# A two-layer graph network for 128 graphs: stages spread over eleven slots, and a new order of work on every engine

## The chip, the cores and the metric

The kernel runs on one core of a Trainium2 chip. The metric is the device time of the program in microseconds. The core has TensorE (PE, the matrix engine), VectorE (DVE), ScalarE (ACT), GpSimd (POOL) and SyncE (SP, which here only issues DMAs), each with its own queue that it works through strictly in order. What an engine needs from another it awaits on a semaphore.

## What is computed

For each of 128 graphs with 128 nodes of 512 features there is a layer of attention over the nodes and then a graph attention layer, each on the normalized and rectified input and with a residual:

```python
# --- layer 0 ---
h = jnp.maximum(_layernorm(x), 0.0)
q, k, v = proj(h, Wq, bq), proj(h, Wk, bk), proj(h, Wv, bv)      # 8 heads of 64
scores = einsum('bhqd,bhkd->bhqk', q, k) * SCALE * (adj + adj)
x = x + (softmax(scores) @ v) @ Wo.T + bo
# --- layer 1 ---
h = jnp.maximum(_layernorm(x), 0.0)
Wh = h @ W
e = leaky_relu(Wh @ a[:512] + (Wh @ a[512:]).T, 0.2)
attention = softmax(where(adj > 0.5, e, -9e15), axis=1)
x = x + elu(attention @ Wh)
```

## The kernel before

Every product in float32 is made of three products in float16: each factor is split into a high and a low part (`split_product`, L515). So each intermediate result is evacuated from PSUM twice or more: ScalarE writes its high part, VectorE or GpSimd subtracts that and writes the low one.

The kernel is a pipeline written out by hand. Time is cut into slots `t`. In slot `t` each engine calls its stages one after another in its own function `slot(t)`, and each stage works on a graph `u` at a fixed distance from `t`: the first norm on `t + 4`, the values on `t + 2`, the scores on `t`, context and output projection on `t - 1`, the product with W1 and the edges on `t - 3`, the attention's output on `t - 4`, the store on `t - 5`. Slots -4 to 5 and the last ones are unrolled, those between run in a hardware loop of four slots a turn (`Counts.run`), 28 turns. The projections for q and k are made for two graphs at once, k in even slots and q in odd ones, in two halves, qk_a and qk_b.

The order of the calls in each `slot(t)` is the order of the queue, and nothing else sets it. TensorE's is: qk_a, scores, qk_b, values, context, W1 (`wh_product`), output (`o_product`), the attention's output (`h_product`), edges.

The eight banks of PSUM are: two for the scores, one each for qk_a and qk_b, `ps_v` shared by values and edges, `ps_wh`, `ps_o`, and `ps_d`, shared by context and attention's output. The names in the profile: `ps_ctx_hout` is `ps_d`, `ps_v_edge` is `ps_v`, `ps_whh` is `ps_wh`; `h` and `h_parts` stand for both norms, `x` for x2, `wh` for wh1 and wh2, the products of Wh with the halves of `a` (`times_a`). `barred` (L1002) is the mask of the pairs without an edge, made for slot `t` and used in the edges. `exp_h` is the exponential of the attention's output, to which VectorE adds x2 (L1068) and GpSimd the rectified part (L477). `rstd` is made by GpSimd as a power, L421 for the first norm and L468 for the second.

Of the kernel before, what the change touches and what calls it, by code (L numbers as in the profile page):

```python
# [34 lines left out]
FIRST_SLOT, LOOP_SLOT = -4, 6  # L35


def preln_gnn_two_layers(nc, x, adj, WkT, WvT, WqT, WoT, W1, bias_columns, bo, a, out):
# [8 lines left out]
    loops = (B - 7 - LOOP_SLOT) // TURNS  # L47
    AFTER = LOOP_SLOT + loops * TURNS
    LAST = B + 5

    ctx = ExitStack()
    with ctx:
# [74 lines left out]
        exp_h = sb("exp_h", [P, E])  # L127
# [159 lines left out]
        def _(sp):  # L287
# [12 lines left out]
            sp.dma_start(x_norm[:, 2], x[2]).then_inc(x_norm_in[2], 16)  # L300
# [13 lines left out]
            def probs_split(t):  # L314
                u = t - 1
# [4 lines left out]
            def turn_probs(t):  # L320
                u = t - 1
# [4 lines left out]
            def load_x_norm(t):  # L326
                u = t + 7
# [5 lines left out]
            def h2_split(t):  # L333
                u = t - 2
# [4 lines left out]
            def turn_h2(t):  # L339
                u = t - 2  # L340
# [5 lines left out]
            def load_adj(t):  # L346
                u = t + 2
# [5 lines left out]
            def load_x_res(t):  # L353
                u = t + 2
# [5 lines left out]
            def store_y(t):  # L360
                u = t - 5
# [6 lines left out]
            def h1_split(t):  # L368
                u = t + 4
# [4 lines left out]
            def turn_h1(t):  # L374
                u = t + 4
# [6 lines left out]
            def slot(t):  # L382
                probs_split(t)
                load_x_norm(t)
                turn_probs(t)
                h2_split(t)
                load_adj(t)
                turn_h2(t)
                store_y(t)
                h1_split(t)  # L390
                load_x_res(t)
                turn_h1(t)
# [6 lines left out]
        def _(pool):  # L399
# [3 lines left out]
            pool.wait_ge(ident_made, 2)  # L403
            nc.gpsimd.affine_select(out=ident[:], in_=ident[:], compare_op=ALU.not_equal, fill=1.0, base=0,
                                    pattern=[[-1, P]], channel_multiplier=1).then_inc(ident_made, 1)
            pool.wait_ge(ident_made, 3)
# [8 lines left out]
            def rstd_1(t):  # L415
                u = t + 4
# [6 lines left out]
            def x_and_bias(t):  # L423
                u = t - 1
# [15 lines left out]
            def probs_over_sum(t):  # L440
                u = t
                if has(u):
                    pool.wait_ge(inv_scaled, n(u + 1))
                    for heads in HALVES:
                        nc.gpsimd.tensor_tensor(probs[:, u % 2, heads], probs[:, u % 2, heads],  # L445
                                                row_inv_scaled[:, u % 2, heads].unsqueeze(2)
# [47 lines left out]
        def _(pe):  # L494
# [52 lines left out]
            def scores(t):  # L547
                if has(t):
# [3 lines left out]
                    if t >= 1:  # L552
                        pe.wait_ge(scores_masked, n(t))
# [580 lines left out]
```

## Time and profile before

| | us |
|---|---|
| median of 3 runs | 2326.33 (2323.57 to 2328.03) |
| the profiled execution | 2324.02 |
| its span, first to last instruction | 2322.1 |
| TensorE, VectorE, ScalarE, GpSimd busy | 2080.5, 1698.8, 1629.6, 1413.5 |
| mean granted clock of TensorE | 0.99 of full speed |

Busy time is the union of an engine's instructions. A matmul's end is modelled, so that its length holds the time until its result is there, while the next one has begun; how long a stage takes is read from the start of its first matmul to the start of the next stage's. The kernel is uniform over most of its span, so one turn of the loop stands for 28.

### The profile page before, as it was taken

What the parts mean: (1) busy time and instruction counts of PE and PEld (TensorE: products, weight loads), DVE (VectorE), ACT (ScalarE), POOL (GpSimd) and SP (SyncE); (2) the same over time, 40 slices, a digit from 0 to 9 for tenths busy, and PEclk for the clock granted to TensorE, in tenths of its full rate; (3) what the DMA queues carried; (4) which work ended last, traced back from release to release, by engine and by line L of the source; (5) the groups of instructions that cost most, each with busy time, mean ns of one, the idle gap of its engine ahead of it and who ended that gap; (6) DMA issues with size and microseconds to landing.
All of it is one profiled execution on the core that took longest, in us unless ns stands there. A gap on an engine that the chain in (4) does not pass through costs nothing.

```text
span 2322.1 us, 53980 instructions
## 1 busy us (share of the span) xinstructions
PE 2080.5 (90%) x17551; PEld 1249.3 (54%) x17551; DVE 1698.8 (73%) x4152; ACT 1629.6 (70%) x4491; POOL 1413.5 (61%) x1416
## 2 busy tenths in 40 slices
PE   4999999999999999999999999999999999999985
PEld 3555555555555555555555555555555555555552
DVE  6677777777777777777777777777777777777774
ACT  3677777767777767777777777777777777677774
POOL 1556666666666666666666666666666666666663
PEclk9999999999999999999999999999999999999997
DMA  5455454444444444444444444444444444444432
GB/s 171 91 109 113 103 112 108 107 110 110 107 104 111 113 98 113 113 102 112 108 107 111 109 107 103 111 113 99 112 113 102 112 109 107 112 109 108 100 86 59
DMA packets 611640, 249.90 MB, mean 108 GB/s; under 512 B 545040, under 2 KB 561424, under 8 KB 610960
## 3 DMA queue, kind: packets, MB, share of 16 engines
q1 hardware_dynamic: 611600, 249.39, 46.4%
q8 instruction: 22, 0.36, 0.1%
q14 instruction: 18, 0.15, 0.0%
HBM read 81.53 MB, written 33.55 MB: 50 GB/s over the span
## 4 chain that ended last, share of the span: by engine, by line
DVE 37%; ACT 19%; issue 17%; POOL 13%; PE 11%; DVEq 1%; DMA 1%; ACTq 0%; POOLq 0%; SPq 0%
DVE scrap L936 5%; DVE h_parts L895 5%; ACT probs L736 4%; ACT qk L683 4%; ACT h L718 3%; ACT h L779 3%; POOL rstd L421 3%; PE ps_o L519 3%; POOL rstd L468 3%; DVE stats L959 3%; POOL p_parts L459 3%; POOL probs L445 3%; DVE x L1057 3%; DVE qk_hi L905 3%; PE ps_o L522 2%
## 5 line engine op out<-in xcount | busy, mean ns | idle before, releaser
L413 POOL TENSOR_TENSOR qk_lo<-qk,qk_hi 128x512 f16<-128x512 f32 x256 | 311.0, 1234 | 365.9 <-DVE qk_hi L905 365.9
L736 ACT ACTIVATE probs<-probs,neg_max 128x128 f32<-128x128 f32 x1024 | 395.4, 397 | 0.8 <-DVE neg_max L952 0.8
L421 POOL TENSOR_TENSOR rstd<-var_eps,minus_half 128x1 f32<-128x1 f32 x128 | 70.1, 548 | 449.5 <-DVE var_eps L911 449.5
L519 PE MATMUL ps_o<-woT_lo,ctxT_hi 128*128 128x512 f16 x512 | 195.7, 382 | 141.1 <-DVE ctxT_lo L897 141.1
L459 POOL TENSOR_TENSOR p_parts<-probs,p_parts 128x512 f16<-128x512 f32 x256 | 290.9, 1156 | 0.1
L779 ACT ACTIVATE h<-x,shift,rstd 128x512 f32<-128x512 f32 x128 | 104.2, 814 | 240.3 <-DVE shift L919 240.3
L445 POOL TENSOR_TENSOR probs<-probs,row_inv_scaled 128x512 f32<-128x512 f32 x256 | 260.3, 1036 | 3.2 <-DVE row_inv_scaled L1011 3.2
L761 ACT ACTIVATE p_parts<-probs 128x512 f16<-128x512 f32 x256 | 161.3, 630 | 124.9 <-POOL probs L445 124.8
L718 ACT ACTIVATE h<-x_norm,shift,rstd 128x512 f32<-128x512 f32 x128 | 104.2, 814 | 173.1 <-DVE shift L919 173.1
L981 DVE SCALAR_TENSOR_TENSOR leaky<-ps_v_edge,edge_relu 128x128 f32<-128x128 f32 x128 | 37.3, 292 | 236.6 <-ACT edge_relu L694 236.6
L736 ACT ACTIVATION_READ_ACCUMULATOR probs<-probs,neg_max 128x1 f32 x1024 | 202.1, 197 | 0.0
L519 PE MATMUL ps_whh<-w1T_lo,h2T 128*128 128x512 f16 x512 | 198.5, 388 | 3.0 <-DVE wh_lo L897 3.0
L520 PE MATMUL ps_whh<-w1T_hi,h2T 128*128 128x512 f16 x512 | 197.1, 385 | 0.0
L936 DVE CUSTOM_DVE_ANT_0 scrap<-ps_whh,a_row,undo 128x512 f32<-128x512 f32 x256 | 189.0, 738 | 7.8 <-ACT wh_hi L752 7.7
L520 PE MATMUL ps_o<-woT_hi,ctxT_lo 128*128 128x512 f16 x512 | 194.6, 380 | 0.0
L519 PE MATMUL ps_v_edge<-wvT_lo,h1T 128*128 128x512 f16 x512 | 193.6, 378 | 0.6
L520 PE MATMUL ps_v_edge<-wvT_hi,h1T 128*128 128x512 f16 x512 | 193.8, 378 | 0.0
L895 DVE TENSOR_TENSOR h_parts<-h,h_parts 128x512 f16<-128x512 f32 x256 | 176.2, 688 | 17.3 <-ACT h_parts L723 6.2
L519 PEld LDWEIGHTS ps_o<-woT_lo,ctxT_hi 128*128 128x128 f16 x512 | 49.9, 97 | 246.5 <-DVE ctxT_lo L897 153.2
L947 DVE SCALAR_TENSOR_TENSOR probs<-ps_scores,undo,adj_sb 128x512 f32<-128x512 f32 x256 | 179.8, 744 | 0.8 <-PE ps_scores L561 0.8
L919 DVE TENSOR_SCALAR shift<-mean_var,rstd 128x1 f32<-128x1 f32 x256 | 54.7, 214 | 164.2 <-POOL rstd L421 96.4
L477 POOL TENSOR_TENSOR y<-exp_h,relu_h 128x512 f32<-128x512 f32 x128 | 161.9, 1265 | 11.7 <-DVE exp_h L1068 11.7
(131 smaller groups left out, 6420.6 us busy)
## 6 DMA issues: line engine op xcount, KB each, us to landing
x_norm<-in_x SPq DMA_DIRECT2D x128, 256.0 KB, 2.9
x_res<-in_x SPq DMA_DIRECT2D x128, 256.0 KB, 2.9
out<-y SPq DMA_DIRECT2D x128, 256.0 KB, 2.2
adj_sb<-in_adj SPq DMA_DIRECT2D x128, 64.0 KB, 1.8
h1T<-h_parts SPq DMA_TRANSPOSE x128, 3.4
pT<-p_parts SPq DMA_TRANSPOSE x128, 4.5
h2T<-h_parts SPq DMA_TRANSPOSE x128, 3.1
w_raw<-in_WkT SPq DMA_DIRECT2D x1, 1024.0 KB, 5.2
```

Of the source, the lines that this page charges most:

```text
L413: nc.gpsimd.tensor_tensor(qk_lo[at], qk[:, f0:f0 + 2], qk_hi[at], ALU.subtract).then_inc(done, 1)
L445: nc.gpsimd.tensor_tensor(probs[:, u % 2, heads], probs[:, u % 2, heads], row_inv_scaled[:, u % 2, heads].unsqueeze(2) .to_broadcast([P, H ...
L459: nc.gpsimd.tensor_tensor(p_parts[:, 1, heads], probs[:, u % 2, heads], p_parts[:, 0, heads], ALU.subtract).then_inc(p_lo_made, 1)
L477: nc.gpsimd.tensor_tensor(y[:, u % 2], exp_h[:], relu_h[:], ALU.add).then_inc(y_made, 1)
L519: pe.matmul(dst, a_hi(c), b_lo(c), start=(c == 0), stop=False)
L520: pe.matmul(dst, a_lo(c), b_hi(c), start=False, stop=False)
L718: nc.scalar.activation(h1[:], x_norm[:, u % TURNS], ACT.Relu, bias=shift[:, 0:1], scale=rstd[:, 0:1]).then_inc(h1_made, 1)
L736: ins = nc.scalar.activation(probs[:, u % 2, h], probs[:, u % 2, h], ACT.Exp, bias=neg_max[:, u % 2, h:h + 1], accum_out=row_sum[:, u % 2, ...
L779: nc.scalar.activation(h2[:], x2[:, u % TURNS], ACT.Relu, bias=shift[:, 1:2], scale=rstd[:, 1:2]).then_inc(h2_made, 1)
L895: nc.vector.tensor_tensor(dst, src, hi, ALU.subtract).then_inc(done, 1)
L936: nc.vector.tensor_tensor_reduce(out=scrap[:], in0=ps_wh[:], in1=a_row[:, half], scale=(undo[:, 3:4], undo[:, 6:7])[half], scalar=0.0, op0 ...
L947: ins = nc.vector.scalar_tensor_tensor(out=probs[:, u % 2, j * 4:(j + 1) * 4], in0=ps_s[:, j * E:(j + 1) * E].rearrange("p (h s) -> p h s" ...
```

## The change

The pipeline has eleven slots for a graph instead of ten. Slots now run from -5, the loop begins with slot 8 (28 turns as before), and the last slot is B + 5. The stages take their graph as an argument, so that `slot(t)` shows the distances. Context and output projection work on `t - 2` instead of `t - 1`, the edges on `t - 4` instead of `t - 3`, the attention's output on `t - 5` instead of `t - 4`, the store on `t - 6`; VectorE and GpSimd begin the first norm at `t + 5`, and its ScalarE part stays at `t + 4`.

All five engines get a new order. Some stages are cut in two, so that something can stand between the halves: norm and high part, masking and row maxima, edges and their maximum, residual and statistics, rectified and exponential part, and GpSimd's two multiplications by the inverse sum.

Some instructions change too. VectorE's casts that make `qk_hi` become `tensor_tensor(..., qk, qk, max)`; `att_norm` and `row_inv_scaled` are made by `tensor_tensor` with a broadcast operand instead of `tensor_scalar`. The exponential of the attention's output is written into its PSUM bank in place, and VectorE's sum reads it there. There are new waits: `barred` for the edges of the graph four slots back, `wh_product` for `wh2_made`, the high parts of attention and Wh for the attention's output before; context waits for `elu_x_made`.

```diff
-FIRST_SLOT, LOOP_SLOT = -4, 6
+FIRST_SLOT, LOOP_SLOT = -5, 8
-    loops = (B - 7 - LOOP_SLOT) // TURNS
+    loops = (B - 8 - LOOP_SLOT) // TURNS
-    LAST = B + 5
+    LAST = B + 6
+                h1_split(t + 4)
+                load_adj(t + 2)
+                turn_h1(t + 4)
+                store_y(t - 6)
+                probs_split(t - 1)
+                load_x_norm(t + 7)
+                turn_probs(t - 1)
+                h2_split(t - 2)
+                load_x_res(t + 1)
+                turn_h2(t - 2)
...
+                probs_over_sum(t - 1, 1)
+                probs_low(t - 1, 0)
+                x_and_bias(t - 1)
+                rstd_1(t + 5)
+                att_low(t - 5)
+                probs_low(t - 1, 1)
+                rstd_2(t - 2)
+                qk_low_b(t)
+                probs_over_sum(t, 0)
                 qk_low_a(t)
+                result(t - 5)
...
                 pair_turned(t)
                 project_qk(t, 0, qk_a_psum, qk_a_made)
+                context(t - 2, h_of=t - 6)
                 scores(t)
+                edges(t - 4, values_of=t + 1)
                 project_qk(t, 2, qk_b_psum, qk_b_made)
-                values(t)
-                context(t)
-                wh_product(t)
-                o_product(t)
-                h_product(t)
-                edges(t)
+                o_product(t - 2)
+                wh_product(t - 3)
+                h_product(t - 5, context_of=t - 2)
+                values(t + 2, edges_of=t - 4)
...
+                att_high(t - 5)
+                norm_1(t + 4)
+                context_high(t - 2)
+                edges_relu(t - 4)
+                probs_high(t - 1, 1)
+                norm_1_high(t + 4)
                 evacuate_qk(t, 0, qk_a_psum, qk_a_lo_made, qk_a_made)
                 evacuate_qk(t, 2, qk_b_psum, qk_b_lo_made, qk_b_made)
                 scores_exp(t)
+                wh_high(t - 3)
+                h_relu(t - 5)
+                h_exp(t - 5)
+                edges_exp(t - 4)
+                values_high(t + 2)
+                norm_2(t - 2)
+                norm_2_high(t - 2)
                 probs_high(t, 0)
...
-                    nc.scalar.activation(exp_h[:], ps_d[:], ACT.Exp, scale=undo[:, 4:5]).then_inc(exp_h_made, 1)
+                    nc.scalar.activation(ps_d[:], ps_d[:], ACT.Exp, scale=undo[:, 4:5]).then_inc(exp_h_made, 1)
...
-                    nc.vector.tensor_copy(qk_hi[:, pair_buf(t), t % 2, f0:f0 + 2], qk[:, f0:f0 + 2]).then_inc(done, 1)
+                    nc.vector.tensor_tensor(qk_hi[:, pair_buf(t), t % 2, f0:f0 + 2], qk[:, f0:f0 + 2], qk[:, f0:f0 + 2],
+                                            ALU.max).then_inc(done, 1)
...
+                    if u >= TURNS:
+                        dve.wait_ge(edge_psum, n(u - TURNS + 1))
                     nc.vector.tensor_scalar(barred[:, u % TURNS], adj_sb[:, u % TURNS], 0.5, None, ALU.is_le)\
...
-                    nc.vector.tensor_scalar(att_norm[:], att[:], att_stat[:, 3:4], None, ALU.mult)\
+                    nc.vector.tensor_tensor(att_norm[:], att[:], att_stat[:, 3:4].to_broadcast([P, S]), ALU.mult)\
...
-                    nc.vector.scalar_tensor_tensor(out=exp_h[:], in0=exp_h[:], scalar=1.0, in1=x2[:, u % TURNS],
+                    nc.vector.scalar_tensor_tensor(out=elu_x[:], in0=ps_d[:], scalar=1.0, in1=x2[:, u % TURNS],
```

VectorE's new `slot(t)` is shown by the order of its queue. First, as it stood before, in a slot of the loop, around the place where it makes the context's low part:

```order
291 L947 SCALAR_TENSOR_TENSOR probs<-ps_scores,undo,adj_sb 128x512 x2
292 L952 TENSOR_REDUCE neg_max<-probs 128x8
293 L1002 TENSOR_SCALAR barred<-adj_sb 128x128
294 L895 TENSOR_TENSOR h_parts<-h,h_parts 128x512
295 L905 CAST qk_hi<-qk 128x512 x2
296 L897 SCALAR_TENSOR_TENSOR ctxT_lo<-ps_ctx_hout,ctxT_hi 128x512
297 L1025 RECIPROCAL att_stat<-att_stat 128x1
```

And in the changed kernel at the same place:

```order
322 L887 SCALAR_TENSOR_TENSOR wh_lo<-ps_whh,wh_hi 128x512
323 L992 TENSOR_SCALAR barred<-adj_sb 128x128
324 L887 SCALAR_TENSOR_TENSOR ctxT_lo<-ps_ctx_hout,ctxT_hi 128x512
325 L933 REGISTER_ALU
326 L936 SCALAR_TENSOR_TENSOR probs<-ps_scores,undo,adj_sb 128x512 x2
327 L969 SCALAR_TENSOR_TENSOR leaky<-ps_v_edge,edge_relu 128x128
328 L944 TENSOR_REDUCE neg_max<-probs 128x8
```

The low part of the context has moved from behind the scores' mask, the maxima and the high parts of q and k to a place ahead of them, directly behind `barred`.

TensorE's queue before, at the end of a slot, from the last matmuls of the output projection over the attention's output and the edges to the next slot's qk_a:

```order
748 L522 MATMUL ps_o<-woT_hi,ctxT_hi 128x512 x4
749 L519 MATMUL ps_ctx_hout<-wh_lo,att_hi 128x512
750 L520 MATMUL ps_ctx_hout<-wh_hi,att_lo 128x512
751 L522 MATMUL ps_ctx_hout<-wh_hi,att_hi 128x512
752 L639 REGISTER_ALU
753 L641 REGISTER_ALU
754 L645 MATMUL ps_v_edge<-ident,wh 128x128
755 L647 MATMUL ps_v_edge<-bar,barred 128x128
756 L519 MATMUL ps_qk_a<-h1T,wqT_hi 128x256
```

In the changed kernel, from the last matmuls of the product with W1 over the attention's output to the values, which end the slot:

```order
798 L508 MATMUL ps_whh<-w1T_hi,h2T 128x512 x4
799 L505 MATMUL ps_ctx_hout<-wh_lo,att_hi 128x512
800 L506 MATMUL ps_ctx_hout<-wh_hi,att_lo 128x512
801 L508 MATMUL ps_ctx_hout<-wh_hi,att_hi 128x512
802 L505 MATMUL ps_v_edge<-wvT_lo,h1T 128x512
```

The edges have left the end of the slot for a place between the scores and the second half of qk, and the values stand where they stood.

## Rows read from the trace of the kernel before

**Rows 1.** Waits of TensorE over the span: line, releaser: us, times, longest.

```profile
PE ps_o L519 <- DVE ctxT_lo L897: 141.1, 122, 3.0
...
PE ps_qk_a L519 <- issue: 13.2, 28, 4.4
```

**Rows 2.** Stretches: length, then PE, PEld, DVE, ACT, POOL busy, clock, DMA.

```profile
1211.76:1281.96 70.20, 64.43 (x549) 38.71 (x548) 52.10 (x129) 50.47 (x142) 44.14 (x44) 1.00 0.46 108
2175.64:2192.91 17.27, 16.10 (x138) 9.68 (x137) 12.79 (x33) 12.59 (x36) 11.09 (x11) 1.00 0.44 96
2225.49:2241.32 15.83, 15.83 (x144) 9.77 (x141) 11.99 (x28) 11.26 (x33) 10.45 (x10) 1.00 0.40 88
...
2272.20:2322.10 49.90, 27.46 (x118) 11.10 (x116) 23.23 (x66) 21.08 (x54) 15.72 (x17) 0.74 0.21 53
```

**Rows 3.** Chain of waits, one slot: start, us, what.

```profile
1231.05 0.61 DVE ctxT_lo L897
...
1234.52 0.58 DVE scrap L936
...
1246.90 0.49 ACT ctxT_hi L729
```

**Rows 4.** TensorE's timeline, stage starts, slot 124: start, us, instruction.

```profile
2228.31 0.38 PE L519 MATMUL ps_o<-woT_lo,ctxT_hi 128*128 128x512 f16 x1
...
2230.90 0.38 PE L519 MATMUL ps_ctx_hout<-wh_lo,att_hi 128*128 128x512 f16 x1
...
2231.62 0.32 PE L645 MATMUL ps_v_edge<-ident,wh 128*128 128x128 f32 x1
...
2231.84 0.27 PE L519 MATMUL ps_qk_a<-h1T,wqT_hi 128*128 128x256 f16 x1
...
2234.55 0.23 PE L561 MATMUL ps_scores<-qk_lo,qk_hi 64*128 64x128 f16 x2
...
2235.33 0.28 PE L519 MATMUL ps_qk_b<-h1T,wqT_hi 128*128 128x256 f16 x1
...
2238.06 0.38 PE L519 MATMUL ps_v_edge<-wvT_lo,h1T 128*128 128x512 f16 x1
...
2240.74 0.25 PE L519 MATMUL ps_ctx_hout<-pT,v_hi 128*64 128x128 f16 x2
...
2241.54 0.39 PE L519 MATMUL ps_whh<-w1T_lo,h2T 128*128 128x512 f16 x1
```

**Rows 5.** TensorE's timeline across the loop's edge.

```profile
1199.72 0.32 PE L645 MATMUL ps_v_edge<-ident,wh 128*128 128x128 f32 x1
...
1200.41 0.28 PE L519 MATMUL ps_qk_a<-h1T,wkT_hi 128*128 128x256 f16 x1 [0.31 <-issue]
```

**Rows 6.** Groups by form, 1000 to 1710 us: count, busy us, mean ns, idle before.

```profile
L895 DVE TENSOR_TENSOR h_parts<-h,h_parts 128x512 f16<-128x512 f32 x81 | 55.8, 689 | 3.2 <-DVE stats L959 2.1
...
L905 DVE CAST qk_hi<-qk 128x512 f16<-128x512 f32 x82 | 31.0, 421 | 0.0
L1057 DVE SCALAR_TENSOR_TENSOR x<-ps_o,undo,x_res 128x512 f32<-128x512 f32 x41 | 30.6, 747 | 0.0
...
L771 ACT ACTIVATE relu_h<-ps_ctx_hout,undo 128x512 f32<-128x512 f32 x40 | 27.1, 677 | 0.0
...
L429 POOL TENSOR_TENSOR x_res<-x_res,bo_all 128x512 f32<-128x512 f32 x40 | 50.9, 1273 | 0.0
```

**Rows 7.** Single tiles: ns min/median/max, first and last start.

```profile
L1036 DVE TENSOR_SCALAR att_norm<-att,att_stat x128: 285/286/1229, 126.3 to 2314.1; 128x128 f32<-128x128 f32 x128
...
L468 POOL TENSOR_TENSOR rstd<-var_eps,minus_half x128: 548/927/965, 83.8 to 2295.9; 128x1 f32<-128x1 f32 x128
...
L1002 DVE TENSOR_SCALAR barred<-adj_sb x128: 216/217/220, 59.6 to 2272.2; 128x128 bf16<-128x128 f32 x128
```

**Rows 8.** Timelines of GpSimd and VectorE at one clash.

```profile
1213.00 2.38 POOL L413 TENSOR_TENSOR qk_lo<-qk,qk_hi 128x512 f16<-128x512 f32 x2 [2.88 <-DVE qk_hi L905]
...
1214.24 1.22 DVE L1036 TENSOR_SCALAR att_norm<-att,att_stat 128x128 f32<-128x128 f32 x1
```

More of the change, by code:

```diff
@@ L126, in preln_gnn_two_layers @@
         att_lo = sb("att_lo", [P, S], F16)
-        exp_h = sb("exp_h", [P, E])
+        elu_x = sb("elu_x", [P, E])
+        prob_scale = sb("prob_scale", [P, H])
         relu_h = sb("relu_h", [P, E])
@@ L564, in scores, with values @@
                     mm.then_inc(scores_psum, 1)
-            def values(t):
-                u = t + 2
+            def values(u, edges_of):
                 if has(u):
@@ L719, in norm_1, with norm_1_high @@
                                          scale=rstd[:, 0:1]).then_inc(h1_made, 1)
+            def norm_1_high(u):
+                if has(u):
                     act.wait_ge(h1_made, n(u + 1))
@@ L780, in norm_2, with norm_2_high @@
                                          scale=rstd[:, 1:2]).then_inc(h2_made, 1)
+            def norm_2_high(u):
+                if has(u):
                     act.wait_ge(h2_made, n(u + 1))
@@ L950, in scores_mask, with scores_max @@
                     ins.then_inc(scores_masked, 1)
+            def scores_max(u):
+                if has(u):
                     dve.wait_ge(scores_masked, n(u + 1))
@@ L985, in edges_leaky, with h2_low @@
                       .then_inc(att_max, 1)
-            def h2_low(t):
-                u = t - 2
+            def h2_low(u):
                 if has(u):
@@ L1069, in elu_and_x @@
                                                    op0=ALU.min, op1=ALU.add).then_inc(elu_x_made, 1)
             def slot(t):
-                edges_leaky(t)
-                norm_1_stats(t)
-                norm_1_stats_done(t)
-                h2_low(t)
-                variance(t + 4, 0, aggr1, var1)
-                shifted(t + 4, 0, rstd1, shift1, h1_made)
+                att_over_sum(t - 5)
+                norm_1_stats(t + 5)
+                norm_1_stats_done(t + 5)
+                h2_low(t - 3)
@@ L1078, in slot @@
+                variance(t + 5, 0, aggr1, var1)
+                wh_low(t - 4)
+                barred_pairs(t)
+                context_low(t - 2)
                 scores_mask(t)
-                barred_pairs(t)
-                h1_low(t)
+                edges_leaky(t - 4)
+                scores_max(t)
+                h1_low(t + 4)
                 high_part(t, 0, qk_a_made, qk_a_hi_made)
+                residual(t - 2)
+                shifted(t + 5, 0, rstd1, shift1, h1_made)
+                norm_2_stats(t - 2)
```

273 lines of the change are left out of this document (104 added, 169 removed).

## The prediction

> **What bounds the kernel now.** I looked first at who keeps TensorE waiting. In the list of its waits one line holds nearly everything: the output projection waits for VectorE's low half of the context, ctxT_lo, 141.1 us in 122 waits, and behind it come 13.2 us that the page calls issue, 28 times, once a turn of the hardware loop [rows 1]. So TensorE is late by about 1.16 us in nearly every one of the 128 slots, at one place.
>
> The table of stretches then gives the sizes [rows 2]. A turn of the loop, four slots, takes 70.20 us, 17.55 us a slot. A slot outside the loop takes 17.27 us, and TensorE is busy for 16.10 of them, VectorE for 12.79, ScalarE for 12.59, GpSimd for 11.09. No engine is full. The third row is the one to remember: near the end, when the first layer's norms have run out (slot 124 to 125) but every matmul of a full slot is still there, the slot takes 15.83 us and TensorE is busy for 15.83 of them. That is the measured price of one slot's matmuls when nothing holds them up, at the same granted clock of 1.00.
>
> Why is the slot 17.27 and not 15.83? The chain of waits in order of time shows a loop, and little of it is matmul [rows 3]. It goes from ctxT_lo (1231.05) into the output projection, from there to VectorE's products with a and the second norm (1234.52), through GpSimd's power for the deviation, ScalarE's norm 2, the edges, the first norm and the evacuation of qk_b, and back to the context's high half at 1246.90, whose low half lets the next projection go at about 1248.3. That is 17.3 us after it began. The bound is one long dependence that passes through all engines once a slot, because in each engine's queue an instruction of one graph stands behind one of another that isn't ready.
>
> **The change, part by part.** *The new order cuts this loop.* Context and output projection work on a graph one slot older, the attention's output too, and each engine's queue is arranged anew. I laid the new order out against TensorE running without a stop, with lengths from its timeline [rows 4]: first half of qk 2.71 us (2231.84 to 2234.55), scores 0.78, second half of qk 2.73, a product of 512 columns by four chunks 2.59 to 2.68, attention's output 0.72 with its drain, edges 0.22, context 0.8. TensorE then waits only if what it needs comes late. The places where this could happen are these.
>
> First, ctxT_lo. Before, only the product with W1 (2.6 us) stood between context and projection. Now scores, edges and the second half of qk stand there: 0.78 + 0.22 + 2.73, some 3.7 us. But VectorE's barred stands just ahead of ctxT_lo in its queue, and it has a new wait: for the edges of the graph four slots back, which TensorE issues in this same slot after the scores. So ctxT_lo can't start before 0.78 + 0.22 + about 0.2 of drain = 1.2 us after the context; barred 0.22 [rows 7] and ctxT_lo 0.6 [rows 3] end it near 2.1 us, 1.6 us to spare. Queued behind that wait are the masking of the scores and the row maxima, for which ScalarE's exponentials wait.
>
> Second, the bank that context and attention's output share. Relu and exponential on ScalarE, each about 0.68 us [rows 6], then VectorE's sum, must be done before the next context. Between lie the values and the first half of qk, 2.68 + 2.71 = 5.4 us, against 0.68 + 0.68 + 0.75 and about 0.5 of handing over, 2.6 us. The exponential now writes PSUM in place, and no row shows that write. Its floor is the 0.68 of the write to SBUF, I take that, and even twice that leaves 2 us.
>
> Third, VectorE's own load. Its casts for qk_hi become a two-input maximum: 0.421 us against 0.689 for the same shape [rows 6], twice a slot, +0.54 us. The sum with x2 now reads PSUM; the like sum that makes x2 takes 0.747 from there [rows 6], and I add 0.06 for it. VectorE comes to 12.8 or 13.0 + 0.6 = 13.6 us of 15.83. ScalarE stays at 12.6, GpSimd at 11. On SyncE the transposes of h1 and of the probabilities now follow each other, and the latter lands a few us later; its reader, the context, has moved by a whole slot, which covers that.
>
> *So steady slots fall to TensorE's own 15.83 us.* At the loop's edge a gap remains: from edges to the next qk 0.69 us there against 0.22 elsewhere, 0.47 us a turn [rows 4, 5]. A turn becomes 4 x 15.83 + 0.47 = 63.8 us, 6.4 less than now, and 28 turns give 179 us. Two full slots before the loop and six behind it give 8 x (17.27 - 15.83) = 11.5. That is -191.
>
> *What is paid back.* One more slot of draining: the last stretch takes 49.9 us now at a granted clock of 0.74 [rows 2] for what remains of slot 127 and five more, some 8 to 10 us each, but most of it is the last graph's own chain, which doesn't get longer. I take +6, between 0 and 10. The slot added in front only brings the first norm forward, ahead of the first weights; I take -2. And +8 for small waits, some 0.07 us a slot, because VectorE has little room; more on this below.
>
> **A rule on ports, against the trace.** *GpSimd's and VectorE's instructions hold each other up.* VectorE's att_norm takes 286 ns at the median and 1229 at most [rows 7]; the long one at 1214.24 stands beside GpSimd's two subtractions, 1213.00 to 1215.38, and ends with them [rows 8]. GpSimd's second power takes 927 ns at the median, but 548 at its fastest [rows 7]; it is long where VectorE's sum exp_h, with two operands in SBUF, runs beside it. So two-input instructions hold GpSimd up as casts do, and replacing the casts by a maximum doesn't end the contention. GpSimd in the new order works without a pause from the second variance to the next slot's 8th us, and att_norm, h2_low, barred and perhaps h1_low start inside that. Each could wait for what is left of a GpSimd instruction, at most 1.27 us [rows 6]. With ends from 0 to 4 x 1.27 I take 1.6 in all, half way for the first three: VectorE then fills 13.6 + 1.6 = 15.2 of 15.83 us. That still fits, and the +8 comes from it.
>
> The Trainium skill states this on its page SBUF — State Buffer, section Who interferes with whom: a VectorE instruction with two SBUF inputs, or in a two-port mode, and a GpSimd instruction that reads SBUF exclude each other for the whole instruction, whoever starts first. The trace agrees in both directions, for att_norm (1229 ns) and for the power (927 ns); that a two-input instruction of VectorE itself waits, no row of before shows. By it the waits above would be counted in full for every clash, which is the third rival below.
>
> **The rivals.** *A smaller gain: ctxT_lo is late again.* If barred meets GpSimd's longest instruction it ends up to 1.27 us later, near 3.4 of the 3.7 us that cover ctxT_lo, and with any slip of VectorE by 0.5 us TensorE waits 0.3 to 0.6 us a slot. For it: the new wait stands exactly there. Against it: the GpSimd instruction that runs then has begun before. Price 120 x 0.45 = +54 us: about 2200.
>
> *No change.* Another loop through all engines could close at 17.3 us. For it: in-order queues have made such a loop once. Against it: from the projection's end through VectorE's queue to the next ctxT_lo I count about 10 us and 2.8 of matmul, under 15.83. About 2326.
>
> *Slower: VectorE is bound by the port.* If every instruction of VectorE with two SBUF operands (h1_low, h2_low, two maxima, att_norm, the row scale) and barred waits for one or two of GpSimd's, 13.6 grows. It decides as soon as these waits pass 17.55 - 13.6 = 3.95 us a slot; at 0.75 us for each of seven, 5.25 us, a slot takes 18.85, and 120 x 1.3 makes +156: about 2480. Against it: the second maximum runs while GpSimd has nothing to do, and after a wait VectorE goes on while GpSimd waits.
>
> **How the numbers follow.** The profiled execution took 2324.0 us. 2324.0 - 191 + 6 - 2 + 8 = 2145, and the median of the runs lies 2.3 us above the profiled execution: 2147. Chances: 0.68 for this, 0.22 for the smaller gain, 0.03 for no change, 0.07 for slower. Down the range goes to 2116: no small waits (-8), no drain (-6), and one to two us off each of the ten slots in front of the loop, which I left as they are. Up it takes in most of the smaller gain, to 2225. A measurement of this kernel tells about 0.2% from no change, 4.7 us. Faster by more than that 0.91, within it 0.02, slower 0.07.
>
> **What would show it.** If right: a stretch of four loop slots takes 64 us, TensorE is busy for 99% of it at a clock of 1.00, and ctxT_lo is gone from its waits. The context's bank and qk_lo don't appear there either. VectorE is busy for about 13.6 us a slot, with its longest idle before the residual sum, which now waits for the projection. Att_norm, h2_low or barred show lengths over a microsecond where GpSimd runs. It is wrong if TensorE still waits for ctxT_lo, now behind barred; if VectorE never idles; if the granted clock of a full TensorE falls below 1.00; or if the drain grows by more than 10 us.

## The result, and the profile after

The changed kernel takes 2087.85 us (median of 4 runs, 2086.68 to 2089.73) against 2325.37 us for the kernel before on the same chip. The ratio is 0.898, 95% interval 0.896 to 0.899. The forecast was 2147 us with a range of 2116 to 2225: the direction and the mechanism hold, but the time is below the range.

| us | before | after |
|---|---|---|
| median | 2325.37 | 2087.85 |
| span of the profiled execution | 2322.1 | 2084.9 |
| a turn of the loop, four slots | 70.20 | 62.16 |
| a slot of the loop | 17.55 | 15.54 |

From the page of the profile of the changed kernel come its busy times and, by engine, the shares of the chain of work that ended last (before, VectorE held 37% of that chain and TensorE 11%):

```profile
PE 2011.3 (96%) x17551; PEld 1287.5 (62%) x17551; DVE 1821.6 (87%) x4152; ACT 1644.8 (79%) x4491; POOL 1404.1 (67%) x1417
...
PE 95%; DVE 2%; issue 1%; DMA 1%; ACT 1%; POOL 0%; SPq 0%; POOLq 0%; ACTq 0%; DVEq 0%
```

TensorE is 95% of the chain. Its waits over the whole span, to set beside [rows 1]:

```profile
PE ps_whh L490 <- DVE largest L838: 13.5, 2, 7.3
PE ps_ctx_hout L505 <- DVE elu_x L1056: 11.5, 4, 3.5
PE ps_qk_a L505 <- issue: 9.0, 3, 8.0
PE ps_whh L490 <- DVE largest L843: 8.7, 1, 8.7
PE ps_ctx_hout L505 <- POOL att_lo L440: 7.9, 2, 4.7
PE ps_whh L505 <- DMA h2T<-h_parts: 6.6, 1, 6.6
PE ps_o L505 <- DVE ctxT_lo L887: 6.0, 4, 2.7
```

The 141.1 us of waiting for ctxT_lo are 6.0, in four waits, all in the drain. No line has a count near 128, and between 130 and 1990 us the profile shows no wait of TensorE at all; what is left belongs to the fill (the weights' scales, `largest`, and one stop of 8.0 us) and to the drain, the last slots in which no new graph comes in. The stretches, to set beside [rows 2]: two turns of the loop, and the last 54.9 us.

```profile
1207.27:1269.43 62.16, 62.16 (x551) 40.01 (x549) 55.66 (x130) 50.99 (x141) 43.76 (x45) 1.00 0.50 122
1269.43:1331.60 62.17, 62.17 (x551) 39.98 (x549) 55.66 (x130) 51.00 (x141) 43.78 (x45) 1.00 0.51 122
...
2030.00:2084.90 54.90, 25.58 (x100) 9.72 (x98) 20.37 (x52) 15.18 (x33) 10.76 (x12) 0.66 0.19 44
```

TensorE is busy for all 62.16 us of a turn, at the full granted clock. VectorE is busy for 13.9 us a slot. Here are the starts of TensorE's stages in one slot of the loop, to set beside [rows 4]. They also show that the values don't stand where they stood: they came between the second half of qk and the context, and now they end the slot, behind the attention's output.

```profile
1238.09 0.27 PE L505 MATMUL ps_qk_b<-h1T,wqT_hi 128*128 128x256 f16 x1
...
1240.71 0.38 PE L505 MATMUL ps_o<-woT_lo,ctxT_hi 128*128 128x512 f16 x1
...
1243.30 0.38 PE L505 MATMUL ps_whh<-w1T_lo,h2T 128*128 128x512 f16 x1
...
1245.89 0.38 PE L505 MATMUL ps_ctx_hout<-wh_lo,att_hi 128*128 128x512 f16 x1
...
1246.54 0.38 PE L505 MATMUL ps_v_edge<-wvT_lo,h1T 128*128 128x512 f16 x1
...
1249.13 0.27 PE L505 MATMUL ps_qk_a<-h1T,wkT_hi 128*128 128x256 f16 x1
...
1251.84 0.25 PE L505 MATMUL ps_ctx_hout<-pT,v_hi 128*64 128x128 f16 x2
...
1252.64 0.23 PE L547 MATMUL ps_scores<-qk_lo,qk_hi 64*128 64x128 f16 x2
...
1253.41 0.32 PE L627 MATMUL ps_v_edge<-ident,wh 128*128 128x128 f32 x1
...
1253.63 0.27 PE L505 MATMUL ps_qk_b<-h1T,wkT_hi 128*128 128x256 f16 x1
```

From 1238.09 to 1253.63 it is 15.54 us. The stages take 2.62 for the second half of qk, 2.59 for each of the three long products, 0.65 for the attention's output, 2.71 for the first half of qk, 0.80 context, 0.77 scores, 0.22 edges. In [rows 4] the second half of qk takes 2.73, the attention's output 0.72 and the values 2.68.

Where in the run the time went is read from the first matmul of the scores of graph 0, of graph 5 and of graph 127. First the timeline of the kernel before, then that of the changed one:

```profile
56.09 0.25 PE L561 MATMUL ps_scores<-qk_lo,qk_hi 64*128 64x128 f16 x2
...
132.46 0.23 PE L561 MATMUL ps_scores<-qk_lo,qk_hi 64*128 64x128 f16 x2
...
2263.01 0.23 PE L561 MATMUL ps_scores<-qk_lo,qk_hi 64*128 64x128 f16 x2
```

```profile
44.92 0.23 PE L547 MATMUL ps_scores<-qk_lo,qk_hi 64*128 64x128 f16 x2
...
118.22 0.23 PE L547 MATMUL ps_scores<-qk_lo,qk_hi 64*128 64x128 f16 x2
...
2011.73 0.29 PE L547 MATMUL ps_scores<-qk_lo,qk_hi 64*128 64x128 f16 x2
```

| stretch | before | after | difference |
|---|---|---|---|
| start to scores of graph 0 | 56.1 | 44.9 | -11.2 |
| graph 0 to graph 5 | 76.4 | 73.3 | -3.1 |
| graph 5 to graph 127, 122 slots | 2130.6 | 1893.5 | -237.0 |
| graph 127 to the end | 59.1 | 73.2 | +14.1 |
| span | 2322.1 | 2084.9 | -237.2 |

### The profile page after: what moved, and what is told of

Read it like the earlier page. It is cut to its first block, busy times and chain, and to the rows that moved or that the text cites. A ratio compares the mean times of both kernels' runs of the same rounds, so it can differ in the third digit from the quotient of the medians.

```text
span 2084.9 us, 54364 instructions
## 1 busy us (share of the span) xinstructions
PE 2011.3 (96%) x17551; PEld 1287.5 (62%) x17551; DVE 1821.6 (87%) x4152; ACT 1644.8 (79%) x4491; POOL 1404.1 (67%) x1417
## 4 chain that ended last, share of the span: by engine, by line
PE 95%; DVE 2%; issue 1%; DMA 1%; ACT 1%; POOL 0%; SPq 0%; POOLq 0%; ACTq 0%; DVEq 0%
PE ps_qk_a L505 5%; PE ps_o L505 5%; PE ps_qk_a L506 5%; PE ps_qk_a L508 5%; PE ps_whh L505 5%; PE ps_whh L506 5%; PE ps_whh L508 5%; PE ps_qk_b L505 5%; PE ps_o L506 5%; PE ps_qk_b L506 5%; PE ps_qk_b L508 5%; PE ps_o L508 5%; PE ps_v_edge L505 5%; PE ps_v_edge L506 5%; PE ps_v_edge L508 5%; PE ps_scores L547 5%
## 5 line engine op out<-in xcount | busy, mean ns | idle before, releaser
L717 ACT ACTIVATE probs<-probs,neg_max 128x128 f32<-128x128 f32 x1024 | 398.4, 390 | 15.5 <-DVE neg_max L944 14.1
L446 POOL TENSOR_TENSOR p_parts<-probs,p_parts 128x512 f16<-128x512 f32 x256 | 351.9, 1375 | 1.5 <-ACT p_parts L742 1.3
L404 POOL TENSOR_TENSOR qk_lo<-qk,qk_hi 128x512 f16<-128x512 f32 x256 | 296.5, 1158 | 9.9 <-DVE qk_hi L895 9.9
L433 POOL TENSOR_TENSOR probs<-probs,row_inv_scaled 128x512 f32<-128x512 f32 x256 | 273.5, 1068 | 2.8 <-DVE row_inv_scaled L1000 2.8
L733 ACT ACTIVATE wh_hi<-ps_whh 128x512 f16<-128x512 f32 x128 | 76.5, 598 | 228.8 <-PE ps_ctx_hout L508 227.4
L885 DVE TENSOR_TENSOR h_parts<-h,h_parts 128x512 f16<-128x512 f32 x256 | 192.6, 752 | 11.1 <-DVE stats L950 5.9
L462 POOL TENSOR_TENSOR y<-elu_x,relu_h 128x512 f32<-128x512 f32 x128 | 163.1, 1274 | 45.6 <-DVE elu_x L1056 33.4
L895 DVE TENSOR_TENSOR qk_hi<-qk 128x512 f16<-128x512 f32 x256 | 176.4, 689 | 4.9 <-ACT qk L665 0.6
L418 POOL TENSOR_TENSOR x_res<-x_res,bo_all 128x512 f32<-128x512 f32 x128 | 163.4, 1277 | 0.0
L665 ACT ACTIVATE qk<-ps_qk_b,b_scaled,undo 128x256 f32<-128x256 f32 x256 | 131.2, 563 | 38.7 <-PE ps_qk_b L508 38.7
L1041 DVE SCALAR_TENSOR_TENSOR x<-ps_o,undo,x_res 128x512 f32<-128x512 f32 x128 | 96.0, 750 | 66.7 <-issue 65.6
```

The lines of the kernel that those rows point to most:

```text
L404: nc.gpsimd.tensor_tensor(qk_lo[at], qk[:, f0:f0 + 2], qk_hi[at], ALU.subtract).then_inc(done, 1)
L418: nc.gpsimd.tensor_tensor(x_res[:, u % TURNS], x_res[:, u % TURNS], bo_all[:], ALU.add)\
L446: nc.gpsimd.tensor_tensor(p_parts[:, 1, heads], probs[:, u % 2, heads], p_parts[:, 0, heads], ALU.subtract).then_inc(p_lo_made, 1)
L717: ins = nc.scalar.activation(probs[:, u % 2, h], probs[:, u % 2, h], ACT.Exp, bias=neg_max[:, u % 2, h:h + 1], accum_out=row_sum[:, u % 2, ...
L885: nc.vector.tensor_tensor(dst, src, hi, ALU.subtract).then_inc(done, 1)
L895: nc.vector.tensor_tensor(qk_hi[:, pair_buf(t), t % 2, f0:f0 + 2], qk[:, f0:f0 + 2], qk[:, f0:f0 + 2], ALU.max).then_inc(done, 1)
```

## The experiments

All ran beside the kernel before. The scale for small differences is the changed kernel itself, run again beside e9 to e11 as the run e12:

> The changed kernel once more, on the chip of the three runs above, to compare them with: 2088 within 0.2%.

Measured: 2089.04 us, 2084.86 to 2089.82 in five runs.

**Is TensorE the bound?** e1 gives it a little more to do.

```diff
+                    pe.matmul(ps_o[:], ctxT_hi[:, 0], wT_lo["o"][:, 0], start=True, stop=True)
                     split_product(ps_o[:], lambda c: ctxT_hi[:, c], lambda c: ctxT_lo[:, c],
```

> The changed kernel with one more matmul of 512 columns a slot, in front of the output projection, whose result is overwritten. If TensorE alone sets the slot (my theory), every slot grows by the 0.2155 us between two such matmuls: 128 x 0.2155 = 27.6 us, 2088 + 28 = 2115. If a dependence through the other engines still sets it and TensorE only looks full, the matmul hides and the time stays at 2088 (to 2095).

Measured: 2117.65 us, +29.8 for an expected 27.6. A slot went from 15.54 to 15.76. What TensorE gets, the kernel pays in full: it is the bound, and no dependence on another engine hides the added matmul.

**Which move cut the loop?** e2 puts a single stage of VectorE back.

```diff
                 barred_pairs(t)
-                context_low(t - 2)
                 scores_mask(t)
                 edges_leaky(t - 4)
                 scores_max(t)
                 h1_low(t + 4)
                 high_part(t, 0, qk_a_made, qk_a_hi_made)
+                context_low(t - 2)
                 residual(t - 2)
```

> The changed kernel with one stage of VectorE put back where the kernel before had it: ctxT_lo behind the scores' mask, the maxima, h1's low part and the first high part of qk. Theory of the loop: ctxT_lo then ends near 4.9 us after its place now, TensorE waits for it some 3 us a slot, and VectorE waits for the projection right behind it, so the loop ctxT_lo, projection, residual closes through VectorE's queue: 13.9 us of VectorE's work + 2.8 of projection + about 1 of port waits = 17.7 us a slot, 2088 + 122 x 2.2 = 2355, about the kernel before. Rival, that the gain is in the distances of the stages and not in the place of ctxT_lo: the 0.4 and 0.9 us of VectorE's idle time take most of it up, under +0.5 us a slot, at most 2150.

Measured: 2622.52 us, 1.13 times the kernel before. With all stages at their new distances, this one place costs more than the whole gain, so the rival falls; but the expected 2355 us was short by 267 us. The loop that comes back passes through ctxT_lo, but it is shorter than the one of the kernel before: the residual stands directly behind ctxT_lo, and VectorE idles 4.42 us there until the projection is done. Here are TensorE's wait and the stretch of one slot:

```profile
PE ps_o L505 <- DVE ctxT_lo L887: 351.2, 128, 5.3
```

```profile
1236.20:1256.34 20.14, 17.40 (x139) 10.31 (x137) 14.42 (x33) 12.57 (x35) 11.21 (x12) 0.92 0.40 94
```

The wait itself is 351.2 / 128 = 2.74 us a slot, as the expectation had it (3 us). But the slot takes 20.14, 4.6 more than 15.54, and the granted clock of the slot is 0.92. The timeline shows what happened behind the wait:

```profile
1246.22 0.39 PE L505 MATMUL ps_o<-woT_lo,ctxT_hi 128*128 128x512 f16 x1 [2.74 <-DVE ctxT_lo L887]
...
1250.28 0.61 PE L505 MATMUL ps_whh<-w1T_lo,h2T 128*128 128x512 f16 x1
```

The projection takes 4.06 us instead of 2.59, the product after it 2.82. TensorE stood still for 2.74 us and then some of its matmuls ran at half pace, 1.2 instead of 2.4 GHz: in this slot the slower matmuls cost 1.47 + 0.23 us beyond the wait. The kernel before waited 1.1 us at the same place and kept a clock of 1.00 [rows 2].

**Do the new instructions matter?** e3 takes all three kinds out of the changed kernel; e4 puts two of them, the maximum for qk_hi and `tensor_tensor` for att_norm, into the kernel before. Only e3's edit is shown.

```diff
-                    nc.vector.tensor_tensor(qk_hi[:, pair_buf(t), t % 2, f0:f0 + 2], qk[:, f0:f0 + 2], qk[:, f0:f0 + 2],
-                                            ALU.max).then_inc(done, 1)
+                    nc.vector.tensor_copy(qk_hi[:, pair_buf(t), t % 2, f0:f0 + 2], qk[:, f0:f0 + 2]).then_inc(done, 1)
...
-                    nc.vector.tensor_tensor(row_inv_scaled[:, u % 2], row_inv[:, u % 2], prob_scale[:], ALU.mult)\
-                      .then_inc(inv_scaled, 1)
+                    nc.vector.tensor_scalar(row_inv_scaled[:, u % 2], row_inv[:, u % 2], 2.0 ** PROB_BITS, None,
+                                            ALU.mult).then_inc(inv_scaled, 1)
...
-                    nc.vector.tensor_tensor(att_norm[:], att[:], att_stat[:, 3:4].to_broadcast([P, S]), ALU.mult)\
+                    nc.vector.tensor_scalar(att_norm[:], att[:], att_stat[:, 3:4], None, ALU.mult)\
```

> The changed kernel with three kinds of VectorE's instructions put back: casts for qk_hi, tensor_scalar for att_norm and for row_inv_scaled. My theory: TensorE sets the slot, VectorE has 1.3 us idle a slot; the casts even give it 0.5 us more, and clashes with GpSimd cost under 1.3 us, so no change: 2088, within 0.3%. Rival, that the substitutions are what keeps VectorE and GpSimd out of each other's way: some clash lands on the path to ctxT_lo or to the masks, and the time grows by 0.2 us a slot or more, over 2110.

> The kernel before with two kinds of the new instructions, the two-input maximum for qk_hi and tensor_tensor for att_norm, and nothing else. Theory of the loop: both qk_hi stand in the loop ahead of ctxT_lo, 2 x (0.60 - 0.335) = +0.53 us a slot, and att_norm's clash of 0.93 us in one slot of four may go, -0.23: +0.3 us x 122 = +37, about 2362. Rival, contention is what costs and the new instructions take it away: a time below 2325, down to 2295.

Measured: e3 2087.4 us, the same as the changed kernel; e4 2368.06 us, 1.9% slower than the kernel before, for an expected 2362. Casts or maxima, VectorE has room for both once TensorE is the bound. Where VectorE stands in the loop, the new forms cost time: e4 is 44 us slower, 0.36 us a slot, and its TensorE waits 214.7 us for ctxT_lo instead of 141.1. So these instructions have no part in the gain; it comes with the distances and the order. The other changed instruction, the exponential written into PSUM in place, and the other moved stages had no run of their own. Nor does `tensor_tensor` avoid the clash with GpSimd. Here are the lengths of att_norm, first as `tensor_tensor` in the changed kernel, then as `tensor_scalar` in e3:

```profile
L1022 DVE TENSOR_TENSOR att_norm<-att,att_stat x128: 281/1041/1047, 116.1 to 2074.5; 128x128 f32<-128x128 f32 x128
```

```profile
L1021 DVE TENSOR_SCALAR att_norm<-att,att_stat x128: 277/976/1017, 118.7 to 2078.4; 128x128 f32<-128x128 f32 x128
```

Either form takes over 0.9 us at the median where it takes 0.28 alone, because in a slot of the new loop it starts while GpSimd makes y:

```profile
1234.69 1.27 POOL L462 TENSOR_TENSOR y<-elu_x,relu_h 128x512 f32<-128x512 f32 x1
...
1235.07 1.04 DVE L1022 TENSOR_TENSOR att_norm<-att,att_stat 128x128 f32<-128x128 f32 x1
```

Y runs to 1235.96, and att_norm, started at 1235.07, ends at 1236.11. Here an instruction of VectorE with two inputs in SBUF waits for one of GpSimd, which no row of before had shown. It is what the Trainium skill says on its page SBUF — State Buffer, section Who interferes with whom: a VectorE instruction with two SBUF inputs contends with a GpSimd instruction that reads SBUF. The trace agrees, with 1.04 us here instead of 0.28.

**How much room has VectorE?** e5 and e6 add one and two row maxima of a constant tile of 1024 elements. The result isn't used; the rest is as it was. The edit of e5 is shown; e6 has `range(2)`.

```diff
+            def more_work(u, i):
+                if has(u) and u >= 4:
+                    nc.vector.tensor_reduce(spare[:, i], a_row[:].rearrange("p a (b c) -> p (a b) c", b=4), AX_X, ALU.max, negate=True)
...
                 high_part(t, 0, qk_a_made, qk_a_hi_made)
+                for i in range(1):
+                    more_work(t, i)
                 residual(t - 2)
```

> The changed kernel with one more instruction of VectorE a slot, ahead of the residual sum: row maxima of a constant tile of 1024 elements, about 1.13 us from its start to the next. TensorE sets the slot and VectorE has 0.41 + 0.89 = 1.3 us of idle a slot, both behind this place: my theory says no change, 2088 to 2095. Rival, that VectorE already sets the slot together with TensorE because its waits for GpSimd's port are counted as busy time: +1.13 x 122 = +138, 2225.

> The same with two such instructions, 2.26 us. Now 2.26 - 1.3 = 0.96 us a slot go beyond VectorE's idle time: 122 x 0.96 = +117, about 2205, more if TensorE's waits bring its granted clock down as in the run with the late ctxT_lo. If it stays under 2120, VectorE's slack is larger than its idle time says.

Measured: 2130.28 and 2263.2 us. Both theories miss e5: it costs 42 us, 0.35 a slot, between nothing and 1.13. E6 lies 58 us above the 2205 expected for it. In the loop VectorE no longer idles, and one of its instructions has grown:

```profile
1223.90:1239.62 15.72, 15.62 (x139) 10.02 (x138) 15.48 (x34) 12.56 (x36) 10.90 (x11) 1.00 0.48 120
```

```profile
1236.56 1.66 DVE L886 TENSOR_TENSOR h_parts<-h,h_parts 128x512 f16<-128x512 f32 x1
...
1236.52 1.15 POOL L447 TENSOR_TENSOR p_parts<-probs,p_parts 128x512 f16<-128x512 f32 x1
```

H1's low part takes 1.66 us instead of 0.68, since VectorE now comes to it while GpSimd subtracts (1236.52 to 1237.67). In the changed kernel that subtraction had just ended. TensorE's new waits are for the transpose of the probabilities, 24.0 us in 67 waits, and for the values' low part, 6.6 us in 17. On SyncE that transpose stands behind that of h1, for which h1's low part is needed; that the longer low part delays it is argued from this order. So the idle 1.3 us of VectorE were not all free: some 1.13 - 0.35 = 0.8 us could be used. E6 adds 133 us to e5, 1.1 us a slot, nearly the whole length of the second instruction. At this point VectorE is the bound: it idles 0.2 us in the 100 us from 1200 to 1300, and TensorE waits 156.2 us for its sum elu_x.

**Was the new wait of barred a danger?** e10 moves it behind the leaky sum.

```diff
-                barred_pairs(t)
                 context_low(t - 2)
                 scores_mask(t)
                 edges_leaky(t - 4)
+                barred_pairs(t)
                 scores_max(t)
```

> The changed kernel with barred moved from ahead of ctxT_lo to behind the leaky sum, so that ctxT_lo and the masks no longer stand behind the new wait for the edges. My theory: TensorE doesn't wait for ctxT_lo in the loop, so nothing changes, 2088 within 0.3%. The rival that I gave 0.22, barred in front of ctxT_lo as a risk: a gain of 5 us or more, 2083 or less.

Measured: 2087.54 us, no change. Barred itself took 304 ns at the median in the changed kernel against 217 before, and ctxT_lo came in time behind it.

**Where did the loop's gap go?** In [rows 5] edges and next qk stand 0.69 us apart at the edge of the loop, 0.22 elsewhere. The changed kernel has no such gap. e7 cuts its loop elsewhere: `slot(t)` of TensorE begins with the second half of qk and ends with the next slot's first half, context, scores and edges.

```diff
             def slot(t):
-                pair_turned(t)
-                project_qk(t, 0, qk_a_psum, qk_a_made)
-                context(t - 2, h_of=t - 6)
-                scores(t)
-                edges(t - 4, values_of=t + 1)
                 project_qk(t, 2, qk_b_psum, qk_b_made)
...
                 values(t + 2, edges_of=t - 4)
...
+                pair_turned(t + 1)
+                project_qk(t + 1, 0, qk_a_psum, qk_a_made)
+                context(t - 1, h_of=t - 5)
+                scores(t + 1)
+                edges(t - 3, values_of=t + 2)
```

> The changed kernel with TensorE's hardware loop cut at another place: the same order of all matmuls, but the jump stands behind the edges' two short matmuls and ahead of the second half of qk, as in the kernel before it stood behind the edges. Theory: a jump costs some 0.5 us of the queue's time, and is hidden where long matmuls are already handed over, as behind the values; behind the edges' 0.22 us it shows again: 28 x 0.47 = +13, 2101. Rival: the 0.47 us of the kernel before were a wait for another engine that crossed the same edge: no change, 2088.

Measured: 2088.39 us, no change and no gap. So it isn't the short matmuls. e9 then cuts the loop of the kernel before behind the values (the lines for the first slots are left out).

```diff
                 values(t)
+
+            def rest(t):
                 context(t)
                 wh_product(t)
...
                 edges(t)
...
+            def turned_slot(t):
+                rest(t)
...
+                slot(t + 1)
...
+            n.run(turned_slot, first)
```

> The kernel before with TensorE's hardware loop cut behind the values instead of behind the edges, all matmuls in the same order. Theory, refined: the jump shows where the queue has just stood in a wait (the edges wait for wh1) and so has nothing handed over; behind the values it has 2.6 us of matmuls ahead of it and the jump vanishes. The 0.47 us at the edge goes, perhaps all 0.93 us by which a turn is longer than four slots outside the loop: 28 x 0.47 = -13 (2312) to 28 x 0.93 = -26 (2299). Rival: the jumps of the other four engines make the gap, no change, 2325.

Measured: 2322.54 us against 2322.62, ratio 1.000 (0.999 to 1.001). But the trace changed. These are the waits of TensorE, to set beside [rows 1]:

```profile
PE ps_o L519 <- DVE ctxT_lo L910: 150.3, 122, 3.0
...
PE ps_qk_a L519 <- issue: 4.1, 1, 4.1
```

Of the 28 gaps called issue, 13.2 us in all, one stands in the fill, 4.4 us in the kernel before and 4.1 here. (The prediction counted it as one of the loop's.) The other 27, 8.8 us, are gone, and the waits for ctxT_lo have grown by 9.2 us to 150.3. In the kernel before the gap stood inside time that TensorE had to spare, so it cost nothing, and taking it away gave nothing. The gap is seen where the queue has just stood in a wait: at the edge of the loop the attention's output takes 0.93 us until the edges start, against 0.65 in slots of the drain where wh1 is ready. It isn't seen behind the values, nor in e7 behind edges that wait for nothing. The refined theory was right about the gap and wrong about the time: of its -13 to -26 us nothing came.

**What makes a slot 15.54 and not 15.83?** e8 moves the context between the two quarters of the first half of qk.

```diff
...
-                project_qk(t, 0, qk_a_psum, qk_a_made)
+                project_qk(t, 0, qk_a_psum, qk_a_made, (0,))
                 context(t - 2, h_of=t - 6)
+                project_qk(t, 0, qk_a_psum, qk_a_made, (1,))
                 scores(t)
```

> The changed kernel with the context's matmuls moved between the two quarters of qk_a, away from the scores and edges, which stay behind the second quarter. Nothing else moves. Theory: the slot is 15.54 and not 15.83 because context, scores and edges now stand in one row and a change from 128-row matmuls with 256 or 512 columns to the small ones costs 0.1 us once a slot instead of three times: one more change costs 0.1 us, 122 x 0.1 = +12, 2100. Rival: the 0.29 us were hidden waits alone, and the place of the context costs nothing: 2088. If the probabilities' transpose lands too late for the earlier place, a wait for it shows in the trace.

Measured: 2133.26 us, and uneven, 2111.19 to 2146.73 in four runs. The profiled one has 24.9 us of waits for the probabilities' transpose, now needed 1.3 us sooner; why its landing differs so much from run to run was not pursued. The price of the place itself is read from a slot without such a wait:

```profile
1224.19 0.27 PE L505 MATMUL ps_qk_a<-h1T,wkT_hi 128*128 128x256 f16 x1
...
1225.60 0.25 PE L505 MATMUL ps_ctx_hout<-pT,v_hi 128*64 128x128 f16 x2
...
1226.40 0.28 PE L505 MATMUL ps_qk_a<-h1T,wkT_hi 128*128 128x256 f16 x1
...
1227.81 0.23 PE L548 MATMUL ps_scores<-qk_lo,qk_hi 64*128 64x128 f16 x2
...
1239.84 0.27 PE L505 MATMUL ps_qk_a<-h1T,wqT_hi 128*128 128x256 f16 x1
```

The two quarters take 1.41 us each, 2.82 in all, where the undivided half takes 2.71; and the slot is 15.65 instead of 15.54. So this change from long matmuls to the context's small ones costs 0.1 us. Before the scores it costs the same, since the first half of qk takes 2.71 us in both kernels, ahead of the scores before and of the context now, and the second half, with a long product behind it, 2.62. The kernel before makes two such changes a slot, ahead of the scores and of the context; the new order makes one, because there context and scores follow each other. That is 0.09 us, the values' 2.68 against 2.59.

The other part is two waits that the profile doesn't call waits. In the kernel before, the second half of qk to the values takes 2.63 us in the fill, where there are no edges yet. In slot 124 it takes 2.73, and VectorE's leaky sum, which frees the bank, ends just before the values start. Here is TensorE's timeline of the kernel before in the fill, then VectorE's in slot 124 (the values' start at 2238.06 is in [rows 4]):

```profile
83.56 0.28 PE L519 MATMUL ps_qk_b<-h1T,wkT_hi 128*128 128x256 f16 x1
...
86.19 0.38 PE L519 MATMUL ps_v_edge<-wvT_lo,h1T 128*128 128x512 f16 x1
```

```profile
2237.62 0.29 DVE L981 SCALAR_TENSOR_TENSOR leaky<-ps_v_edge,edge_relu 128x128 f32<-128x128 f32 x1 [1.80 <-ACT edge_relu L694]
```

2237.62 + 0.29 = 2237.91, and 0.15 us later the values begin.

The second is the edges' wait for wh1, the product with a. In slot 124 VectorE's last instruction for it ends at 2231.56 and the edges start at 2231.62, 0.72 us after the attention's output. In two slots of the drain wh1 is ready earlier, and from the attention's output to the edges it is 0.65 us, the same as from the attention's output to the values in the new order. So a change to the edges' matmul costs nothing by itself. Here are VectorE in slot 124, then TensorE in the drain, both of the kernel before:

```profile
2231.48 0.08 DVE L936 DVE_READ_ACCUMULATOR2_ANT wh<- 128x1 f32 x1
```

```profile
2262.10 0.38 PE L519 MATMUL ps_ctx_hout<-wh_lo,att_hi 128*128 128x512 f16 x1
...
2262.75 0.27 PE L645 MATMUL ps_v_edge<-ident,wh 128*128 128x128 f32 x1
```

In the loop of the kernel before the same wait is longer: from the attention's output to the edges it takes 0.92 to 1.24 us.

**Can the drain be shortened?** e11 gives the slots after the last scores an order of their own on VectorE and ScalarE.

```diff
+                if n.turn is None and t >= TAIL:
+                    att_over_sum(t - 5)
...
+                    context_low(t - 2)
+                    edges_leaky(t - 4)
+                    edges_max(t - 4)
+                    residual(t - 2)
...
+                    shifted(t - 2, 1, rstd2, shift2, h2_made)
+                    h2_low(t - 2)
+                    times_a(t - 3, 0)
+                    times_a(t - 3, 1)
```

> The changed kernel with another order on VectorE and ScalarE in the six slots after the last scores alone: residual, norm 2 and h2's low part ahead of the products with a, so that the next transpose starts earlier. In the last slots TensorE waits for chains, not they for it: about 3.4 us less from the projection's end to h2's low part in each of two or three slots, -5 to -10 us, 2078 to 2083. Rival: the products with a are then late by as much and the edges wait, no change, 2088.

Measured: 2088.96 us against 2089.04 for the changed kernel beside it. The rival's time holds. TensorE no longer waits for h2's transpose there (6.6 us in the changed kernel). In its place it waits 2.2 us for Wh's low part, 1.0 more for elu_x, which frees the bank of the attention's output, and 1.0 more at the edges; the rest wasn't traced. No run beat the changed kernel.

## Why the prediction was wrong in size

**What bounds the kernel before: right.** The loop through all engines existed and passed through ctxT_lo. E2 brings a loop through ctxT_lo back by one move, e4 lengthens the old one by slower instructions of VectorE, and e9 shows that a gap taken from TensorE's queue alone gives nothing.

**TensorE becomes the bound: right.** It is busy for all of a turn, ctxT_lo has left its waits, and e1 shows the price of a matmul in full.

**The slot at 15.83 us: the step that failed.** It was read from slot 124, where TensorE is busy for 15.83 of 15.83 us, and called the price when nothing holds the matmuls up. Something did: 0.11 us for the leaky sum and 0.07 for wh1, both hidden because the modelled end of a matmul lies 0.17 us behind the start of the next one; and one more change between long and small matmuls, 0.09, which the new order doesn't make. The remaining 0.02 is rounding. The runs showed 15.54. Over the 122 slots that is 0.29 x 122 = 35 us.

**The gap of 0.47 us a turn: wrong.** It was added to a turn in which TensorE doesn't wait. E7 and e9 don't show it where the queue hasn't just waited, and the new loop doesn't either. 28 x 0.47 = 13 us. These two terms take the -191 of the prediction to -239; the 122 slots from graph 5 to graph 127 show -237.0.

**The small waits, +8: not there.** VectorE's waits for GpSimd came in part where the prediction put them, att_norm at 1041 ns, but they fitted: VectorE is busy for 13.9 us a slot, where the prediction had 15.2 with these waits. Its longest idle time stands before the products with a (0.89) and not, as foretold, before the residual (0.41). E5 shows how near the edge was: one more instruction of 1.13 us costs 42 us.

**Front and end: both mis-sized, with opposite signs.** Before the first scores it is -11.2 us, not -2. The chain of the kernel before holds a whole norm for each of the first graphs between the weights; in the new one only its statistics and deviation are on the chain. And the first half of qk just ahead of the first scores takes 5.21 us before, behind a stop of 4.4 us and at half pace, but 2.71 now, behind a stop of 0.9. The slots of graphs 0 to 4 give another 3.1.

The drain cost +14.1, not +6, and this is one of the prediction's own signs of being wrong, a drain that grows by more than 10 us. The trace of the changed kernel has a new wait there, three times:

```profile
2024.38 0.33 PE L505 MATMUL ps_ctx_hout<-pT,v_hi 128*64 128x128 f16 x2 [3.53 <-DVE elu_x L1056]
```

The context waits until VectorE's sum has read the bank that it shares with the attention's output. In the loop the values and the first half of qk stand between the two and cover this, as the prediction counted; in the drain they are gone, and with the exponential in place the context has to wait for the sum as well. How much of the 14.1 us is due to this was not tested; e11 shows only that another order of one stretch on VectorE and ScalarE doesn't shorten the drain.

Together: -46 for the steady slots, -8 for the small waits, -9 in front, -3 in the fill's tail and +8 in the drain lead from the forecast -179 to the measured -237.

**The rivals.** The smaller gain named barred's new wait; e10 finds it free. That VectorE is bound by the port needed waits of 3.95 us a slot; att_norm's 0.76 us, barred's 0.08 and the two low parts' 0.08 come to 0.9. In e6, with 2.26 us more to do, VectorE does become the bound.

The range failed with the slot: its lower end allowed for no waits and no drain, but took 15.83 as a floor that nothing could undercut.

## What to carry to other kernels

Before you take a stretch in which an engine is busy throughout as its floor, compare each stage's length with the same stage where its waits can't bind, as in the fill; a modelled end can cover a wait of a tenth of a microsecond. Here 0.29 us a slot, from two such waits and one change of matmul shape, came to 35 us of 2088. When one dependence passes through every engine, look for the instruction that stands in a queue behind work it doesn't need: here e2 shows that the place of one such instruction decides over more than the whole gain, while e3 shows that the form of three others changed nothing. Idle time of an engine that shares a port is room only as long as its instructions don't slide onto those of its neighbour.

## What the runs showed of the hardware

- Behind a wait of TensorE of 2.74 us a slot some of its matmuls ran at half pace, 1.7 us more a slot (e2, granted clock 0.92); waits of 1.1 us at the same place left the granted clock at 1.00 (the kernel before).
- A change from matmuls of 128 rows and 256 or 512 columns to the small ones of context or scores costs TensorE about 0.1 us (2.71 against 2 x 1.41 us in e8). A change to the edges' 128 by 128 costs nothing that shows (0.65 us either way).
- The jump of the hardware loop left a gap of 0.47 us on TensorE where its queue had just waited (the kernel before), and none behind matmuls that waited for nothing (e7) or behind the long ones of the values (e9).
- A two-input `tensor_tensor` of VectorE waits for a running instruction of GpSimd as `tensor_scalar` does: att_norm takes 1041 ns at the median against 976, and about 280 alone; h1's low part takes 1.66 us instead of 0.68 (e5).
- The exponential written into PSUM in place takes 0.66 us; into SBUF it took 0.67.
